# The causal masks of an attention's second pass, moved from TensorE products to GpSimd selects

### What is the reference?

```python
def _L0_attn_b_ref(x, Wqkv, bqkv, Wproj, bproj):
    B, T, C = x.shape
    n_head = 16
    hd = C // n_head
    x_proj = x @ Wqkv + bqkv
    ...
    att = jnp.einsum('bhtd,bhsd->bhts', q, k) * (1.0 / jnp.sqrt(jnp.float32(hd)))
    causal = jnp.tril(jnp.ones((T, T), dtype=bool))
    att = jnp.where(causal, att, jnp.float32(-jnp.inf))
    att = jax.nn.softmax(att, axis=-1)
    y = att @ v
    y = jnp.transpose(y, (0, 2, 1, 3)).reshape(B, T, C)
    return y @ Wproj + bproj
```

### What does the change do?

- The mask products go, with their tables `places` and `mask`. Instead GpSimd sets the exponentials above the diagonal to zero with a select (`cut_probs`) once both groups of a step are exponentiated; a select covers both groups (2 x 128 columns), and units 1 and 8 have two of them. `times_v` waits for the unit's selects. The selects of units 0, 1, 2, 7, 8 and 9 stand half a step behind their step in GpSimd's list.
- `probs` becomes one tile a buffer, so that one instruction reaches both groups.
- Of the two halves normalised in a block, the second is now normalised in slot 1, not 2, and both begin at 13.2, not 14.4; VectorE prepares it in slot 1 too.
- In slot 3 the casts of the stacks stand at 10.2 to 16.2, not 6.3 to 12.2.

```diff
+    ON_DIAGONAL = [u for u, unit in enumerate(PASS2) if any(t0 == BT * j for j, t0, _ in unit)]
...
-    LAY_OUT_AT, PREPARE_AT, PIECES = (6.3, 7.6, 10.2, 12.2), 6, 2
-    NORMALISE_AT = (14.4, 15.5, 16.5, 17.5)
+    LAY_OUT_AT = [(6.3, 7.6, 10.2, 12.2)] * 3 + [(10.2, 12.2, 14.2, 16.2)]
+    PREPARE_AT, PIECES = 6, 2
+    NORMALISE_AT = (13.2, 14.7, 16.7, 18.7)
...
-        probs = [[sb(f"probs{k}_{i}", [P, CH]) for i in range(4)] for k in range(2)]
+        probs = [sb(f"probs{k}", [P, 4, CH]) for k in range(2)]
...
+                def cut_probs(quad, step):
+
+                    u, p = step // 2, step % 2
+                    cols, col = [], 0
+                    for j, t0, t1 in PASS2[u]:
+                        if t0 == BT * j:
+                            cols.append(col)
+                        col += HD * (t1 - t0)
+                    pool.wait_ge(exp_done, 2 * STEPS * quad + 2 * step + 2)
+                    for col in cols:
+                        m = probs[u % 2][:, p::2, col:col + P]
+                        last = g.affine_select(out=m, in_=m, pattern=[[0, 2], [1, P]], compare_op=ALU.is_ge, fill=0.0,
+                                               base=0, channel_multiplier=-1)
+                    last.then_inc(cut, 1)
...
-                    tasks = []
+                    tasks = [(u * 2 + p + 0.5, lambda step=2 * u + p: cut_probs(quad, step))
+                             for u in ON_DIAGONAL for p in range(2)]
...
-                    if q in (0, 2) and (more, None, more2)[q]:
-                        hb, s = ((2 * b + 3, 1), None, (2 * b + 4, 0))[q]
+                    if q < 2 and (more, more2)[q]:
+                        hb, s = ((2 * b + 3, 1), (2 * b + 4, 0))[q]
...
-                                tasks += [(LAY_OUT_AT[PIECES * side + e],
+                                tasks += [(LAY_OUT_AT[q][PIECES * side + e],
...
-                    if q in (0, 2) and (more, None, more2)[q]:
-                        tasks += [(PREPARE_AT, lambda: prepare(*((2 * b + 3, 1, b + 1), None, (2 * b + 4, 0, b + 2))[q]))]
+                    if q < 2 and (more, more2)[q]:
+                        tasks += [(PREPARE_AT, lambda: prepare(*((2 * b + 3, 1, b + 1), (2 * b + 4, 0, b + 2))[q]))]
...
                     if k == len(PASS2[u]) - 1:
-                        if diagonals(PASS2[u], False):
-                            last = masked(bank[:, :], 1, g, diagonals(PASS2[u], False))
                         last.then_inc(s2_full, 1)
...
                     pe.wait_ge(exp_done, 2 * STEPS * quad + 4 * u + 4)
+                    if u in ON_DIAGONAL:
+                        pe.wait_ge(cut, 2 * len(ON_DIAGONAL) * quad + 2 * ON_DIAGONAL.index(u) + 2)
```

More of the change, by code:

```diff
@@ L1247, in attention_phase @@
         bv_row, bp_row = sb("bv_row", [P, D]), sb("bp_row", [P, D])
-        places = sb("places", [P, 4, P], BF16)
-        mask = sb("mask", [P, 2, 2, GROUP], BF16)
         stats, moments = sb("stats", [P, TT, 6]), sb("moments", [P, TT, 2])
@@ L1271, in attention_phase @@
         side_stored = [sem(f"att_stored{k}") for k in range(2)]
-        (low_free, v_free, loaded, const_ready, zero_max, weights_ready, mask_zero, mask_ready, above_ready, rounded, split_done, stats_done, moments_done, eps_added, rstd_ready,
+        (low_free, v_free, loaded, const_ready, zero_max, weights_ready, mask_zero, cut, above_ready, rounded, split_done, stats_done, moments_done, eps_added, rstd_ready,
          xn_ready, x_full, x_free, hi_ready, parts_ready, v_ready, v_stored, s1_full, s1_free, row_max_ready,
          row_max_turned, s2_full, exp_done, pv_done, o_free, recip_ready, bias_added) = [sem("att_" + n) for n in (
-             "low_free v_free loaded const_ready zero_max weights_ready mask_zero mask_ready above_ready rounded split_done stats_done moments_done eps_added rstd_ready "
+             "low_free v_free loaded const_ready zero_max weights_ready mask_zero cut above_ready rounded split_done stats_done moments_done eps_added rstd_ready "
              "xn_ready x_full x_free hi_ready parts_ready v_ready v_stored s1_full s1_free row_max_ready "
@@ L1507, in make_masks @@
                                     channel_multiplier=1).then_inc(above_ready, 1)
-                    for m in (places[:, :, :], mask[:, :, :, :]):
-                        g.memset(m, 0.0).then_inc(mask_zero, 1)
                     for s in range(2):
                         g.memset(vs[s][:, :, HD:32], 0.0).then_inc(mask_zero, 1)
-                    pool.wait_ge(mask_zero, 6)
+                    pool.wait_ge(mask_zero, 4)
                     for s in range(2):
@@ L1515, in make_masks @@
                     pool.wait_ge(const_ready, 4)
[L1516 to L1535, removed]
@@ L1737, in exponentiate @@
                     bank = s2_ps[s2_use(q, step, g) % 3]
-                    a(probs[u % 2][2 * g + p][:, 0:n], bank[:, 0:n], ACT.Exp).then_inc(exp_done, 1)
+                    a(probs[u % 2][:, 2 * g + p, 0:n], bank[:, 0:n], ACT.Exp).then_inc(exp_done, 1)
                 def project(hb, j, index):
@@ L1817, in rows_of @@
                     return stack[GROUP * g:GROUP * g + n, at + HD * t0:at + HD * t1]
[L1819 to L1838, removed]
                 def first_wait(quad, unit, g):
@@ L1879, in second_piece @@
                               rows_of(qs[buf], g, SHIFT + 1, p, t0, t1), start=k == 0,
-                              stop=k == len(PASS2[u]) - 1 and not diagonals(PASS2[u], False))
+                              stop=k == len(PASS2[u]) - 1)
                     if k == len(PASS2[u]) - 1:
-                        if diagonals(PASS2[u], False):
-                            last = masked(bank[:, :], 1, g, diagonals(PASS2[u], False))
                         last.then_inc(s2_full, 1)
@@ L1906, in times_v @@
                             last = mm(o_ps[32 * i:32 * i + 32, HD * (t0 - first_t):HD * (t1 - first_t)],
-                                      vs[s][:, NBLK * head + j, :], probs[u % 2][i][:, col:col + w],
+                                      vs[s][:, NBLK * head + j, :], probs[u % 2][:, i, col:col + w],
                                       start=(u == FIRST_U2[half]),
@@ L2006, in _ @@
                         project(hb, hb % 2, j, 8 * hb + j)
-                pe.wait_ge(mask_ready, 20)
                 for unit in range(UNITS1):
```

### What did one profiled run look like?

How to read it: one execution, slowest core, us unless ns; L and a number is a source line. 1 busy time by engine, 2 the same in 40 slices (tenths; PEclk the granted TensorE clock), 3 DMA queues, 4 the chain that set the end, 5 groups by cost and what they waited for, 6 DMA issues and landing times. The chain is left out here.

```text
span 4070.2 us, 78382 instructions
## 1 busy us (share of the span) xinstructions
PE 3703.5 (91%) x26254; PEld 2383.8 (59%) x26254; DVE 2935.1 (72%) x9262; ACT 2248.6 (55%) x4454; POOL 1702.0 (42%) x2042
## 2 busy tenths in 40 slices
PE   4998799999479999999999999999999996999997
PEld 4887566666245555555555555555555553666674
DVE  6997466756467877887787778778877882466675
ACT  0100356665136666666666666666666663566664
POOL 2332024232625555555464555556455510142422
PEclk9999799999669999999999999999999997999999
DMA  1332111111566778677777767787777731021111
GB/s 54 98 103 91 55 47 63 63 45 39 108 113 101 117 103 127 103 115 121 115 115 106 123 112 114 107 121 111 112 124 109 112 43 58 32 63 63 60 45 42
DMA packets 701473, 361.36 MB, mean 89 GB/s; under 512 B 305072, under 2 KB 668080, under 8 KB 701104
## 3 DMA queue, kind: packets, MB, share of 16 engines
q1 hardware_dynamic: 701104, 356.65, 48.9%
HBM read 204.49 MB, written 150.99 MB: 87 GB/s over the span
## 5 line engine op out<-in xcount | busy, mean ns | idle before, releaser
L1738 ACT ACTIVATE att_probs<-att_s 128x512 f32<-128x512 f32 (+1 forms) x2560 | 1319.1, 557 | 754.5 <-PE att_s L1826 429.4
L1637 DVE CUSTOM_DVE_ANT_0 att_s<-att_s,att_above 128x384 f32<-128x384 f32 (+3 forms) x2048 | 957.4, 514 | 190.6 <-PE att_s L1856 190.5
L1878 PE MATMUL att_s<-att_qs,att_ks 49*128 49x512 f32 (+3 forms) x3072 | 916.6, 387 | 101.6 <-ACT att_probs L1738 29.0
L1856 PE MATMUL att_s<-att_ks,att_qs 48*128 48x512 f32 (+3 forms) x3072 | 961.2, 407 | 23.6 <-POOL att_ks L1492 13.5
L1640 DVE TENSOR_REDUCE att_maxima<-att_s 128x1 f32<-128x512 f32 x1024 | 668.4, 682 | 248.6 <-PE att_s L1856 243.3
L1878 PEld LDWEIGHTS att_s<-att_qs,att_ks 49*128 49x128 f32 x3072 | 459.5, 185 | 661.4 <-ACT att_probs L1738 435.9
L1906 PE MATMUL att_o_ps<-att_probs,att_vs 128*32 128x512 f32 (+3 forms) x6144 | 630.2, 497 | 0.5 <-ACT att_probs L1738 0.5
L1856 PEld LDWEIGHTS att_s<-att_ks,att_qs 48*128 48x128 f32 x3072 | 486.1, 188 | 41.1 <-issue 16.9
L1057 PE MATMUL ffn_h2p<-ffn_h,ffn_w 128*128 128x512 f32 x768 | 365.6, 599 | 3.0 <-ACT ffn_h L938 0.9
L1826 PE MATMUL att_s<-att_mask,att_places 64*128 64x64 bf16 (+1 forms) x3072 | 332.7, 205 | 0.0
L1547 POOL TENSOR_TENSOR att_x_res<-att_x_res,att_bp_row 128x512 f32<-128x512 f32 x64 | 81.3, 1283 | 527.6 <-DMA att_x_res<-x 527.1
(11 more groups left out here) (247 smaller groups left out, 6559.9 us busy)
## 6 DMA issues: line engine op xcount, KB each, us to landing
att_staged<-qk_scratch SPq DMA_DIRECT2D x768, 128.0 KB, 7.1
qk_scratch<-att_parts SPq DMA_DIRECT2D x128, 512.0 KB, 3.7
ffn_x<-x SPq DMA_DIRECT2D x64, 512.0 KB, 5.0
ssm_x<-in_L_attn_a_x_dram SPq DMA_DIRECT2D x32, 512.0 KB, 3.8
x<-ssm_y SPq DMA_DIRECT2D x32, 512.0 KB, 2.9
x<-ffn_y SPq DMA_DIRECT2D x32, 512.0 KB, 2.9
att_x<-x SPq DMA_DIRECT2D x32, 512.0 KB, 11.9
v_scratch<-att_v_tok SPq DMA_DIRECT2D x32, 512.0 KB, 3.5
```

The lines of the kernel that those rows point to most:

```text
L1637: last = v.tensor_tensor_reduce(scores, scores, above[:, CH - w:CH], 1.0, -3.0e38, ALU.add, ALU.max, to)
L1738: a(probs[u % 2][2 * g + p][:, 0:n], bank[:, 0:n], ACT.Exp).then_inc(exp_done, 1)
L1856: last = mm(bank[:, col:col + w], rows_of(qs[buf], g, KROWS, p, BT * blk, BT * (blk + 1)), rows_of(ks[buf], g, KROWS, p, t0, t1), start=k ...
L1878: last = mm(bank[:, col:col + w], rows_of(ks[buf], g, SHIFT + 1, p, BT * j, BT * (j + 1)), rows_of(qs[buf], g, SHIFT + 1, p, t0, t1), star ...
```

### How fast was the old version?

| what | value |
|---|---|
| time, median of 3 (lowest to highest) | 4067.5 us (4064.49 to 4070.07) |
| the profiled execution: its time, its span | 4071.99 us, 4070.2 us |
| busy in the span: PE, DVE, ACT, POOL | 91%, 72%, 55%, 42% |
| busy in 2400 to 2800 us, in the attention: PE, DVE, ACT, POOL | 381.4, 321.6, 267.4, 212.3 us |
| granted TensorE clock there | 1.00 |
| mask products on TensorE (L1826) | 3072, 332.7 us busy, 205 ns each |
| the same, busy in 2400 to 2800 us | 60.5 us |
| a select on GpSimd while the masks are drawn, 64x128 bf16 (L1521) | 288 ns |

### What was expected?

TensorE was taken to bound the attention. 4067.5 us less 100 for masks, plus 180 for bias waits and 30 for casts and splits, gave 4178; as new waits partly swallow existing ones, 4150 us was forecast, range 4050 to 4245.

### Did it help?

Run time went up by 6.9%.

The changed kernel takes 4345.88 us (4337.26 to 4363.02) beside 4066.9 us before: ratio 1.0693, 95% interval 1.0672 to 1.0713, that is 279 us slower. The profiled execution has a span of 4348.3 us.

What follows compares the result with a forecast made beforehand.

Steps and rivals of the forecast that it cites:

- Selects stand behind slower tasks in GpSimd's order: On GpSimd, which works in order, selects of unit 2 stand behind the bias of x_res, so TensorE newly waits.
- The select itself: On GpSimd, 16 added a slot, each about 0.5 us for 256 columns: some 8 us a slot.
- the gain on TensorE: In TensorE's queue, removed masks gain 0.13 us in each of twelve stretches: 1.6 us a slot, 100 us in all.
- the wait behind the residual's bias: TensorE before unit 2's product with v: 9.3 us in a block's first slot, 2.8 in its second; fifteen blocks, 180 us.
- casts, splits and the short way from exponential to select: Around the selects, these may cost another 0.5 us a slot, 30 us in all.
- room: GpSimd, busy in 212.3 of 400 us, was said to have room for some 8 us of selects a slot.

### Why the prediction had the direction and missed the size

The kernel went from 4066.9 to 4345.88 us; 4150 us was predicted, with 4245 us as the upper end.

**The main cause.** A slot is worked in ten units, 0 to 9. The selects of the late ones (7 and 8 above all) stand in GpSimd's fixed order behind casts, splits and layer norm of 1.2 to 2 us each. TensorE comes to the product with v soon after the exponentials and waits for the selects, and behind such waits its clock falls to half. With selects on units 0 to 2 only and mask products on units 7 to 9 (and the residual's bias behind the selects) the kernel took 4096.35 us; with selects on all six units and the same bias 4367.92 us. One such wait in the changed kernel: unit 8's last exponentials end at 2422.16 us and TensorE is ready for them at 2422.93, but GpSimd is in a cast and a split without a gap from 2419.79 to 2424.45, with only two older selects between them, and TensorE goes on at 2425.32, after 2.38 us. GpSimd does not let the ready selects pass the split. The Trainium skill's page "PSUM — Partial Sum Buffer", section "Engine vs sequencer instructions", says that its queue is strictly first in, first out, and the trace agrees.

The lost time lies where these waits lie and right behind them. Beside the kernel without masks and selects, a block of four slots is 17.6 us longer in the profiled executions. 10.8 us of that are at the ends of its second and fourth slots (from unit 6 on), and 7.1 us in the first units of the slots that follow; the rest differs little. In a block's first slot the way from unit 0's product with v to unit 1's takes 6.9 us and not 3.9. TensorE is never idle there in either kernel; its granted clock is 0.50 in the one and 1.00 in the other. The selects did not slow the other engines' own instructions: an exponential takes 557 ns before and after, a row maximum of VectorE 514 and 515 ns.

**What was right.** Selects stand behind slower tasks in GpSimd's order, and this makes TensorE wait where it did not before. The select itself was put at 0.5 us and takes 409 ns. That the direction came out was partly luck: the sum lies above the kernel before only by the 180 us for the residual's bias, and that term failed; without it the sum is 3997.5 us.

**Step that failed: the gain on TensorE.** 100 us were expected from two stretches of its queue, and their reading is right: 0.90 us with four masks and 0.71 us without, for the same columns of scores. But a shorter stretch of the queue is not time gained where another engine sets the pace. With the masks gone and no selects in their place the kernel took 4048.48 us, beside 4088.78 us with masks and the same moves of casts and layer norm: 40 us. Where units 1 and 2 are masked, VectorE is busy nearly all the time already before the change (in each line the busy us of TensorE, its weight loads, VectorE, ScalarE and GpSimd, then the granted clock):

```profile
2404.00:2408.00 4.00, 4.00 (x47) 2.25 (x45) 3.97 (x14) 3.15 (x6) 0.00 (x0) 1.00 1.22 143
2408.00:2412.00 4.00, 4.00 (x46) 2.64 (x47) 3.86 (x16) 2.49 (x7) 1.18 (x2) 1.00 1.26 110
```

In these stretches of the kernel before, VectorE is busy 3.97 and 3.86 of 4 us with the row maxima of the first pass. TensorE's 4.00 of 4 hides that, since products of two row groups overlap (two begin at 2405.99). The traces bear it out: in a block's fourth slot the way from unit 1's product to unit 3's takes 6.1 us with masks (casts and layer norm moved) and 6.1 us without, on average.

**Step that failed: the wait behind the residual's bias, put at 180 us.** Forecast were 9.3 us in a block's first slot and 2.8 us in its second. In the changed kernel TensorE waits for the selects of unit 2 for 35.3 us in 15 first slots, 2.4 us each, and for 5.5 us in all in the second slots. In the one at 2443 us, where it is 4.14 us, two things changed. Unit 2's product stood 7.1 us behind unit 0's before (2442.43 to 2449.52); with the clock at half TensorE was ready for it 9.9 us behind (2433.31 to 2443.23). The load of x_res was issued 1.1 us behind unit 0's product before (2443.55), and 2.0 us ahead of it after (2431.31). From issue to landing it took about as long as before, 11.7 and 11.4 us (to 2455.26 and 2442.72). The wait that was left was not what cost, either: with the bias moved behind the selects the kernel took 4367.92 us, 22 us more than the changed kernel. Where the same wait was put into the kernel before, it was 118.5 us long in all and cost 141.5 us, in one run: the price of the wait was about right, its length in this kernel was not.

**Step that failed: casts, splits and the short way from exponential to select, put at 30 us.** This is the term that holds the main cause, and it is nearer 270 us (4367.92 - 4096.35). GpSimd was judged by room (8 us more a slot, and there was room: 1034.71 of 1600 us busy), not by what stands ahead of each select at the moment when TensorE wants it.

**Step left out: the clock.** The sum priced every wait by its own length at the full clock. Two kernels with the same TensorE work, without selects and with them, in the 1600 us from 1300 to 2900 us (first TensorE's busy us and its products; the granted clock is the last figure but two):

```profile
1300.00:2900.00 1600.00, 1517.70 (x10953) 817.36 (x10950) 1278.34 (x4264) 1073.88 (x2144) 880.39 (x776) 0.98 0.75 114
```
```profile
1300.00:2900.00 1600.00, 1453.82 (x9743) 786.16 (x9745) 1143.53 (x3794) 959.95 (x1912) 1034.71 (x1344) 0.90 0.67 102
```

Per 1000 products TensorE is busy 138.6 us and idle 7.5 us without selects, 149.2 and 15.0 us with them. Of the 18.1 us more, 7.5 are idle time and 10.6 are the same products taking longer, at a mean clock of 0.90 for 0.98. The medians of these two kernels are 297 us apart, the profiled executions 271 us (4350.05 and 4079.55 us). In shares of the 271 us that is some 112 us of waiting, which fits the 115.4 us of listed waits, and some 158 us of slower products. The granted clock says nearly the same: from 1250 to 3500 us it is at half for 484 us with selects and for 177 us without, 306 us more, which lose at most half of that, 153 us. Twelve products of the projection of v take 2.93 us at the half clock (2436.43) and 1.68 us at full clock in the kernel before (2444.26). It is not the missing products that bring the clock down: with masks on TensorE and selects together it is 0.89, and the time 4371.83 us; with selects on units 0 to 2 only, where TensorE waits for none, it is 0.99. On the page "TensorE: Matmul & The Clock Gate" the Trainium skill describes, under "A second HAM failure mode: psum-queue depth-cycling", a kernel whose short idle times between groups of products make the clock swing between half and full; the 0.50 and 1.00 of this trace agree. That all of the 158 us is the clock is argued from these figures: no run held the clock up while these waits stayed. The nearest is the wait put into the kernel before: 118.5 us of waits at a clock of 0.96 cost 141.5 us, while 115.4 us of waits at 0.90 go with 297 us.

**What stays open.** The two moves alone cost 26 us (4088.78 us), for which no single wait was found; in the traces a block's second slot is 2.4 us longer with them, about units 2 to 4, and the two slots behind it together 1.7 us shorter. Nor is it shown why the clock is lower still, and the time 22 us longer, with the bias moved behind the selects, where 40 us of waits are gone.

### What carries over to other kernels?

Before moving work onto an engine that is half idle, write down what stands ahead of each new instruction in that engine's order, and compare with when its consumer wants it; free time in the average does not help an instruction that stands behind a 2 us cast. Price a new wait on TensorE by its length, and once more with the products behind it at half the clock: here 18 waits of 118.5 us in all cost 141.5 us, and 90 shorter ones of 115.4 us in all went with 297 us. A product that is removed is worth its time only where no other engine is busy all the time in the same stretch.

### What did the runs show of the hardware that was not expected?

Behind a wait of 2.4 us, with TensorE busy 2.39 of 4 us in two stretches in a row, the clock fell to half, and it stayed there through 12 us in which TensorE was busy all the time (2428 to 2440 us). Fewer and shorter waits did not bring it back: in the stretch from 1300 to 2900 us it was 0.90 in the changed kernel, with 115.4 us of waits for selects from 1250 to 3500 us, longest 4.1 us, and 0.86 with the residual's bias behind the selects, with 75.7 us, longest 2.4 us. Some 18 waits of up to 8.9 us, 118.5 us in all, put into the kernel before, left it at 0.96.
